# Attention scores from 32-row tiles on compact keys, in place of 128-row products on keys spread into zeros

## What was changed

The score products read 32 rows of queries and 32 rows of keys. `k0` and `k1` lose the copies of the row axis, their zeroing and the four DMAs; the zeroed source for the margins of `e_scr` is now `v1`, which VectorE zeroes first, and ScalarE's fill of `v1` waits for these DMAs.

```diff
-        k0 = sb("k0", [P, RG, G, S])
-        k1 = sb("k1", [P, RG, C, S])
+        k0 = sb("k0", [P, G, S])
+        k1 = sb("k1", [P, C, S])
...
-                        for r in range(RG):
-                            own = slice(ROWS * r, ROWS * (r + 1))
-                            sp.dma_start(k1[own, r, :, :], k1_plain[own, :, :]).then_inc(k1_spread, 16)
...
-            Gp.memset(k0[:, 2:RG, :, :], 0.0).then_inc(k0_zeroed[1], 1)
...
-            Gp.memset(v1[:, :, :, :], 0.0).then_inc(v1_zeroed, 1)
-            Gp.memset(k1[:, :, :, :], 0.0).then_inc(k1_zeroed, 1)
...
-            for r in range(RG):
-                own = slice(ROWS * r, ROWS * (r + 1))
-                for g in range(2, G):
-                    A.activation(k0[own, r, g, :], chunks(bank(K0_BANK[1]))[own, g - 2, :], ACT.Identity, bias=setup("bk")[own, g:g + 1]).then_inc(k0_ready[1], 1)
+            for g in range(2, G):
+                A.activation(k0[:, g, :], chunks(bank(K0_BANK[1]))[:, g - 2, :], ACT.Identity, bias=setup("bk")[:, g:g + 1]).then_inc(k0_ready[1], 1)
...
-                    copy(k1_plain[:, :, :], chunks(bank(K1_BANK))).then_inc(k1_ready, 1)
+                    copy(k1[:, :, :], chunks(bank(K1_BANK))).then_inc(k1_ready, 1)
...
-            V.memset(k0[:, 0:2, :, :], 0.0).then_inc(k0_zeroed[0], 1)
+            V.memset(v1[:, :, :, :], 0.0).then_inc(v1_zeroed, 1)
...
-                    for r in range(RG):
-                        own = slice(ROWS * r, ROWS * (r + 1))
-                        V.tensor_tensor(k0[own, r, 0:2, :], chunks(bank(K0_BANK[0]))[own, :, :], step_bk[own, :, :], ALU.add).then_inc(k0_ready[0], 1)
+                    V.tensor_tensor(k0[:, 0:2, :], chunks(bank(K0_BANK[0])), step_bk, ALU.add).then_inc(k0_ready[0], 1)
...
+                    own = slice(n % RG * ROWS, (n % RG + 1) * ROWS)
                     for i, h in enumerate(heads_of(n)):
                         if a < T:
-                            q, k = q0[:, h // RG, of_tile(u)], k0[:, h % RG, h // RG, :]
+                            q, k = q0[own, h // RG, of_tile(u)], k0[own, h // RG, :]
                         else:
-                            q, k = q1[:, u, h % 2, h // H8, :], k1[:, h % H8 // 2, h // H8, 0:nk]
+                            q, k = q1[own, u, h % 2, h // H8, :], k1[own, h // H8, 0:nk]
                         ins = TE.matmul(bank(n % S_RING)[:, i * S:i * S + nk], q, k, start=True, stop=True)
```

More of the change, by code:

```diff
@@ L259, in _program @@
         o_ext = [o_ext0[:, :, :], Y[:, :, :].rearrange("p t (g q) -> p (t g) q", q=P)]
-        k1_plain = N2
         NORMS = 5 * T
@@ L319, in _program @@
         band_loaded = [sem(f"band_loaded{t}") for t in range(T)]
-        k0_zeroed, k1_zeroed, w0_zeroed, v1_zeroed = [sem(f"k0_zeroed{half}") for half in range(2)], sem("k1_zeroed"), sem("w0_zeroed"), sem("v1_zeroed")
-        k1_spread = sem("k1_spread")
+        w0_zeroed, v1_zeroed = sem("w0_zeroed"), sem("v1_zeroed")
         var_ready, rs_ready = sem("var_ready"), sem("rs_ready")
@@ L368, in _ @@
             sp.dma_start(b1_sb[:, :], b1.rearrange("e (c i) -> (e c) i", i=E * I // P)).then_inc(b1_loaded, 16)
-            sp.wait_ge(k0_zeroed[0], 1)
+            sp.wait_ge(v1_zeroed, 1)
             for u in range(T):
-                sp.dma_start(skewed(e_scr[u], JB, WIN + 1), k0[:, 0, 0:2, :]).then_inc(scr_zeroed, 16)
+                sp.dma_start(skewed(e_scr[u], JB, WIN + 1), v1[:, 0, :, :].rearrange("p h d -> p (h d)")).then_inc(scr_zeroed, 16)
             def windows(u, origin):
@@ L406, in _ @@
                                  bass.AP(w_scr[t].tensor, half * SCR * H8, [[(WIN + 1) * H8, P], [1, JB * H8]])).then_inc(band_loaded[t], 16)
-                    if u == 2 * T - 1:
-                        sp.wait_ge(k1_ready, 1)
-                        sp.wait_ge(k1_zeroed, 1)
-                        for r in range(RG):
-                            own = slice(ROWS * r, ROWS * (r + 1))
-                            sp.dma_start(k1[own, r, :, :], k1_plain[own, :, :]).then_inc(k1_spread, 16)
                 elif step == "finish":
@@ L457, in _ @@
             pool.wait_ge(v0_ready, 1)
-            pool.wait_ge(k0_ready[1], 2 * RG)
+            pool.wait_ge(k0_ready[1], 2)
             def load_expert(e):
@@ L513, in _ @@
                 copy(band[:, t, :, 0:BAND, :], bank(5 + t).rearrange("p (o r h) -> p o r h", o=C, h=H8)[:, :, 0:BAND, :]).then_inc(band_copied, 1)
-            for half in range(2):
-                act.wait_ge(k0_zeroed[half], 1)
             act.wait_ge(pack_loaded["k"], 16)
             act.wait_ge(k0_psum, 2)
-            for r in range(RG):
-                own = slice(ROWS * r, ROWS * (r + 1))
-                for g in range(2, G):
-                    A.activation(k0[own, r, g, :], chunks(bank(K0_BANK[1]))[own, g - 2, :], ACT.Identity, bias=setup("bk")[own, g:g + 1]).then_inc(k0_ready[1], 1)
+            for g in range(2, G):
+                A.activation(k0[:, g, :], chunks(bank(K0_BANK[1]))[:, g - 2, :], ACT.Identity, bias=setup("bk")[:, g:g + 1]).then_inc(k0_ready[1], 1)
             for step, n in ORDER:
@@ L545, in _ @@
                     act.wait_ge(k1_psum, 1)
-                    copy(k1_plain[:, :, :], chunks(bank(K1_BANK))).then_inc(k1_ready, 1)
+                    copy(k1[:, :, :], chunks(bank(K1_BANK))).then_inc(k1_ready, 1)
                 elif step == "values1":
                     act.wait_ge(v1_psum, 1)
-                    act.wait_ge(v1_zeroed, 1)
+                    act.wait_ge(scr_zeroed, 16 * T)
                     for a in range(2):
@@ L622, in _ @@
             after(V.tensor_tensor(setup("vrow_a"), setup("vrow_a"), setup("vrow_b"), ALU.add))
-            dve.wait_ge(scr_zeroed, 16 * T)
-            for half in range(2):
-                dve.wait_ge(k0_zeroed[half], 1)
             for half in range(2):
@@ L754, in _ @@
                 elif step == "l1_in":
-                    if n == 0:
-                        dve.wait_ge(k1_spread, 16 * RG)
                     normed(N2[:, n, :], X2[:, n, :], 6 + n).then_inc(n2_ready, 1)
@@ L869, in _ @@
                         pe.wait_ge(q0_ready, 1)
-                        pe.wait_ge(k0_ready[0], RG)
+                        pe.wait_ge(k0_ready[0], 1)
                     elif n == RG:
                         pe.wait_ge(q0_ready, 2)
-                        pe.wait_ge(k0_ready[1], 2 * RG)
+                        pe.wait_ge(k0_ready[1], 2)
                     elif n == T * PAIRS:
-                        pe.wait_ge(k1_spread, 16 * RG)
+                        pe.wait_ge(k1_ready, 1)
                         pe.wait_ge(v1_ready, 1)
```

## The program it belongs to

```python
x = x + L0_xattn(layernorm(x), ctx)   # relative positions: logits = q.k + q.rel_k[q,k]; out = w.v + w.rel_v[q,k]
x = x + L0_ffn(layernorm(x))          # router argmax over 4 experts, gelu, Wo, layernorm
x = x + L1_xattn(layernorm(x), ctx)   # causal and masked, scores / sqrt(16)
x = x + L1_ffn(layernorm(x))          # ternary weight, 8-bit activations
```

## Baseline

| what | value |
|---|---|
| time, median of 2 | 162.93 us (162.75 to 163.1) |
| profiled execution | 162.35 us; span of its slowest core 160.2 us |
| PE, PEld busy | 128.3 us (80%), 113.4 us (71%) |
| DVE, ACT, POOL busy | 89.1, 60.7, 36.5 us |
| chain by engine | PE 38%, DMA 19%, DVE 15%, SPq 11%, issue 7%, ACT 7% |
| mean granted clock of the cores | 0.92 to 0.98 |

### One profiled run, no edit

The page is one execution under the profiler, slowest core; times in us unless marked ns, Lnnn a source line. Parts: engine busy times, 40 slices in busy tenths (PEclk is TensorE's granted clock), DMA queues, the critical chain, the costliest instruction groups (busy, mean ns, idle before and its releaser), DMA issues.

```text
span 160.2 us, 2829 instructions; the slowest of 8 cores (150.9 to 160.2 us)
## 1 busy us (share of the span) xinstructions
PE 128.3 (80%) x994; PEld 113.4 (71%) x994; DVE 89.1 (56%) x328; ACT 60.7 (38%) x179; POOL 36.5 (23%) x49
## 2 busy tenths in 40 slices
PE   7304999792899607998999999899999967999712
PEld 7204988582687507987899999799999847888300
DVE  5895394788459901547531225025053388769793
ACT  3001213898347933225323020100204847698400
POOL 6899800000420060804000160004000031000110
PEclk9955699999699995699999999999999999999995
DMA  5895028179956449991410008000000000000001
GB/s 85 237 307 185 0 98 194 70 121 245 348 115 260 128 124 272 340 389 38 121 50 4 2 0 255 11 0 0 0 4 0 0 0 0 4 4 0 4 0 66
DMA packets 7337, 16.34 MB, mean 102 GB/s; under 512 B 1692, under 2 KB 3740, under 8 KB 7196
## 3 DMA queue, kind: packets, MB, share of 16 engines
q1 hardware_dynamic: 5820, 10.27, 23.1%
q0 software_dynamic: 1504, 5.90, 11.3%
HBM read 13.01 MB, written 2.87 MB: 99 GB/s over the span
## 4 chain that ended last, share of the span: by engine, by line
PE 38%; DMA 19%; DVE 15%; SPq 11%; issue 7%; ACT 7%; POOL 1%; DVEq 0%; ACTq 0%
PE PS L810 24%; DMA e_scr<-band 6%; DVE XN L592 5%; DMA w_scr<-w 5%; ACT rel L536 5%; PE PS L995 4%; DMA wf_mem<-in_wf 4%; SPq L403 4%; SPq L396 3%; PE PS L886 3%; DMA band<-w_scr 2%; SPq L387 2%; DMA X<-in_x 2%; PE PS L913 2%; PE PS L949 1%
## 5 line engine op out<-in xcount | busy, mean ns | idle before, releaser
L536 ACT ACTIVATE rel<-sm,mx 128x256 f32<-128x256 f32 (+1 forms) x48 | 24.6, 547 | 13.0 <-DVE mx L660 12.9
L427 POOL TENSOR_TENSOR rs<-rs,minus_half 128x1 f32<-128x1 f32 x10 | 6.0, 603 | 73.8 <-DVE rs L588 73.8
L660 DVE CUSTOM_DVE_ANT_0 sm<-PS,rel 128x256 f32<-128x256 f32 x32 | 18.0, 611 | 3.7 <-issue 3.7
L886 PE MATMUL PS<-k,q 128*128 128x256 f32 x64 | 17.2, 412 | 0.4 <-DVE mx L660 0.4
L810 PE MATMUL PS<-w,w_mem 128*128 128x128 f32 x128 | 15.9, 278 | 0.0
L810 PE MATMUL PS<-rel,w_mem 128*128 128x128 f32 x128 | 15.7, 278 | 0.0
L810 PEld LDWEIGHTS PS<-rel,w_mem 128*128 128x128 f32 x128 | 14.9, 192 | 0.4
L810 PEld LDWEIGHTS PS<-w,w_mem 128*128 128x128 f32 x128 | 14.9, 192 | 0.2
L886 PEld LDWEIGHTS PS<-k,q 128*128 128x128 f32 x64 | 12.7, 208 | 2.3 <-DVE mx L660 0.8
L660 DVE CUSTOM_DVE_ANT_0 sm<-PS,mask_add 128x256 f32<-128x256 f32 (+1 forms) x32 | 9.8, 353 | 7.1 <-issue 6.2
L913 PE MATMUL PS<-const_mem,rel 128*128 128x128 f32 x80 | 12.7, 292 | 1.1 <-ACT wt L503 1.0
(11 more groups left out here) (157 smaller groups left out, 223.7 us busy)
## 6 DMA issues: line engine op xcount, KB each, us to landing
w_mem<-in_w POOLq DMA_DIRECT2D x4, 1024.0 KB, 10.7
rel<-e_scr SPq DMA_DIRECT2D x8, 158.0 KB, 3.5
late_mem<-in_late SPq DMA_DIRECT2D x1, 1028.0 KB, 10.9
wf_mem<-in_wf POOLq DMA_DIRECT2D x1, 1024.0 KB, 6.4
w_mem<-in_pack_x SPq DMA_DIRECT2D x1, 768.0 KB, 10.1
e_scr<-band SPq DMA_DIRECT2D x2, 384.0 KB, 4.5
band<-w_scr SPq DMA_DIRECT2D x4, 192.0 KB, 3.7
w_mem<-in_pack_r SPq DMA_DIRECT2D x1, 640.0 KB, 8.1
```

What stands on the lines that cost most here:

```text
L427: Gp.tensor_tensor(rs[:, n:n + 1], rs[:, n:n + 1], minus_half[:, :], ALU.pow).then_inc(rs_ready, 1)
L536: ins = A.activation(dst, sm[:, n % S_RING, i, 0:nk], ACT.Exp, bias=mx[:, a, h:h + 1], scale=-1.0, accum_out=sums[:, a, h:h + 1])
L660: ins = V.tensor_tensor_reduce(out=sm[:, n % S_RING, i, 0:nk], in0=bank(n % S_RING)[:, i * S:i * S + nk], in1=added, scale=1.0, scalar=3.0 ...
L886: ins = TE.matmul(bank(n % S_RING)[:, i * S:i * S + nk], q, k, start=True, stop=True)
```

## Forecast, written ahead of the run

The prediction took TensorE as the chain from about 61 to 126 us, and ScalarE's exponentials in the thirteen score steps behind. 162.9 us plus 0.5 for five score steps gave 163.4, range 161.4 to 165.4.

## Timing with the edit

The kernel now needs 2.8% more time.

The kernel with the change takes 168.06 us (median of 11 runs, 166.41 to 171.31) against 163.27 us before (10 runs beside it, 162.32 to 165.0): ratio 1.0276, 95% interval 1.0222 to 1.033. It is slower, and the time lies above the range that was given.

The account below looks back on a forecast made before the run.

Parts of the forecast that it names:

- the spreading of the keys: Start of the kernel: about 5 us of VectorE and ScalarE work leave, none of it on the path.
- a 32-row tile streams as long as a 128-row product: Score products on TensorE: the number of columns stays, so streaming takes as long as before; a pair has 0.87 us.
- the stretch that it summed: About 61 to 126 us, where TensorE is the chain; five score steps lie in it, plus 0.5 us.
- the last score steps: Thirteen steps behind the five, ScalarE's exponentials the chain: a few drains and some overlap of neighbouring pairs cancel.
- the step's price: Five score steps from about 61 to 126 us, where TensorE is the chain: plus 0.5 us.
- The price of a change of division: Score steps on TensorE: 0.10 us for going in and out of the array's division, an estimate from the weighing.
- The way to the slow side that was named: Five score steps: four unhidden weight loads of 0.19 to 0.21 us each, about 4 us, so about 167; slower: 0.14.

## Review

### Why the prediction was wrong

The main cause of the measured slowdown is TensorE's granted clock in the second attention layer. With 32-row products it falls to 1.2 GHz for 7 to 14 us, depending on the core, in a stage where TensorE is on the chain. With eight 128-row products of ones, which nobody reads, put into the gap ahead of that stage, where TensorE waits for a layer norm, and nothing else changed, the clock stayed at 2.4 GHz on seven of eight cores, the stage took 13.85 us instead of 18.1 and the kernel 164.1 us; with eight 32-row products there, nearly the same engine time, the clock fell and the kernel took 168.4 us on the same chip. So the clock is worth about 4.2 us of the stage (18.1 less 13.85). What is left with the clock held, put down to going into and out of divided rows, is the smaller part: 1.05 us in this stage (13.85 less 12.8) and 1.0 us in the five score steps ahead of it (14.7 less 13.7). That is 6.3 us in all. The kernel lost 4.8 (168.06 against 163.27): with 128-row products on the same compact keys, which add up several heads, it took 161.04 us where the kernel before took 162.43 on that chip. A gain of the rest of the change would fit the 1.5 us between, but those runs overlap and don't show it, so this difference stays open.

Point by point:

- That the spreading of the keys is off the path was right. VectorE's part went from 2.84 to 0.69 us and ScalarE's from 3.37 to 0.84, and the first addition of the relative scores came at 29.4 us in the median core, 29.1 before: the DMA of the relative scores still ends last.
- That a 32-row tile streams as long as a 128-row product was right at equal clock (a float32 pass of 256 columns shows 374 ns against 379). The step that failed stands beside it without being said: that the clock would stay. The prediction summed its terms at the clock of the rows that it read, in a change that leaves three quarters of the rows of each score product out of use. Even before the change a score step of the stretch that it summed took 1.71 us and not 0.87 (core 4, at 64.30 us, at the lower level of the clock).
- That the last score steps (thirteen, by the prediction) cost nothing, because some drains and some overlap cancel, was wrong by about 1 us. By itself this would have stayed inside the range (163.4 and 0.5 more for the step's price and 1.05 for this stage are 164.95); the loss to the clock took the time out of it. The overlap is real: three neighbouring steps of 128 columns took 0.73 us instead of 1.50. It gave nothing at the end; ahead of the layer norm it even made TensorE finish earlier and idle 2.51 us instead of 1.86. With the clock held the stage was still 1.05 us longer than before.
- The price of a change of division, estimated at 0.10 us for going in and out from the column-divided weighing, was half of what rows cost: a step on the chain went from 0.87 to 1.06 us, so 0.19 us. The Trainium skill, page "TensorEngine Tiling (Array Packing)", section "Tiling Modes", says that changing the mode drains the engine and that different tiles can run in parallel; the trace is in line with both (0.33 us of waiting ahead of the weight load that follows a change; 0.73 us for the three overlapping steps).
- The way to the slow side that was named, weight loads no longer hidden because both heads stand in the same rows, gave a time near the measured one (167 us) for a reason that the runs don't bear out: at full clock the step is longer by 0.19 us, not by the 0.8 of four open loads.
- Layer 0 lost its clock too (0.94 to 0.66) and 3 us in the median core, and this was not in the prediction either; but with 32 rows in layer 0 alone the kernel took 161.2 us, no more than the 162.43 before on that chip. The kernel's time is that of the slowest core, and in the profiled executions the latest core reached the first band transposes, where this stage ends, at nearly the same time (61.1 us before, 61.5 after, 60.8 with 32 rows in layer 0 alone). The stage took 25.9 to 31.8 us by core before and 29.2 to 31.0 after: the slower products fell on cores that had been ahead.

What stays open is how the chip weighs rows: 64-row products kept 0.85 in layer 0, between 0.66 and 0.94, but in layer 1 one core in eight stayed at 1.00 and the others fell.

### What to carry to other kernels

When a change lets a product use fewer rows of the array, don't sum it at the clock of the old trace: look for stages where TensorE both idles now and then and is on the chain, and price them at half clock as a rival. The median core and the slowest core can tell different stories; ask which of the two a stage's loss reaches. A gap ahead of a stage that needs the upper clock can be filled with full-row products whose result nobody reads: here 2 us of them gave back 4 us.

### What the runs showed of the hardware

The number of rows in a product mattered to the clock at nearly equal engine time. Sixteen passes of 128 columns took about 2 us either way (2.05 with 128 rows, 1.94 with 32); after the first the stage ran at 1.00, after the second at 0.50 for the next 4 us of core 7. In layer 0, adding 128-row products to the 32-row ones brought the clock from 0.66 to 1.00, with TensorE busier as well. And row tiles do overlap: with different rows and different PSUM banks two score steps of 256 columns took 1.14 us instead of 1.89 with 128 rows, and three of 128 columns 0.73 instead of 1.50.
